# Own part of each graph state moved into the dense tiles, edge part added by an accumulating scatter

### Which function is being tuned?

```python
def gcn_layer(x, W, b, src, dst, num_nodes):      # src, dst: the edges, then one loop for each node
    deg = segment_sum(ones, dst, num_nodes)
    dinv = where(deg > 0, rsqrt(deg), 0.0)
    msg = (x @ W)[src] * (dinv[src] * dinv[dst])[:, None]
    return segment_sum(msg, dst, num_nodes) + b

h = maximum(_layernorm(x), 0.0)
h = gcn_layer(h, W1, b1, ...); h = gcn_layer(h, W2, b2, ...); h = gcn_layer(h, W3, b3, ...)
x = x + h
h = maximum(_layernorm(x), 0.0)
W = zeros((256, 256)).at[src, dst].set(edge_weight)   # only edges with both ends below 256 land in it
return x + h @ W
```

### What does the change do?

The dense part scales each row by kappa = deg^-1.5 of its own node ahead of the matrix product, which is the part of the result that comes from the node itself. The passes now sum over edges only. Pass 1 no longer gathers the destination rows nor keeps them in `own_x`; it makes four indirect gathers a step instead of six. In passes 2 and 3 the plain rows of the sources are loaded in order from `plain`, gathers fetch only the states of sources that have one (other indices are out of bounds and are dropped), and VectorE adds the two under a mask (`combine`). Pass 3 scales its product on ScalarE and adds it to the dense part's rows in `out` by a scatter with `compute_op=ALU.add`; entries that hold no row go to spare rows behind the last node. Each step's scatter waits until that of the step before has landed. States are laid out as `(p u) r` instead of `(u p) r`, and `vout` is written by VectorE instead of ScalarE. The table is laid out by groups of four nodes, and the preamble's running sums are made by VectorE.

```diff
 # GpSimd, pass 1
-                    wait_past(pool, ox_st[p], 16 * i)
                     for u in range(2):
-                        gather(tg[:, p, u, :], node_table, idx_ends_sb[:, s, u:u + 1], tg_ld[p])
-                    for j in range(4):
-                        gather(xe[:, p, j, :], x, idx_ends_sb[:, s, j:j + 1], xe_ld[p])
+                        gather(tgs[:, 2 * s + u, :], node_table, idx_tab[:, s, u:u + 1], tg_ld[p])
+                    for u in range(2):
+                        gather(xe[:, p, u, :], x, idx_ends_sb[:, s, u:u + 1], xe_ld[p])
 # GpSimd, passes 2 and 3
                     for u in range(2):
-                        gather(msg[:, p, u, :], states[0:2 * T, :] if k == 2 else states, slots[:, col, u:u + 1], v_ld[p])
+                        gather(msg[:, p, u, :], V[k - 1], idx_slots[:, col, u:u + 1], v_ld[p], slot_bound)
 # GpSimd, pass 3
+                    wait_past(pool, out_sc[(p - 1) % SLOTS], 32 * ((t + SLOTS - 1) // SLOTS))
                     pool.wait_ge(fin_ready, t + 1 + 4)
                     for u in range(2):
-                        pool.indirect_dma_start(out=out, out_offset=bass.IndirectOffsetOnAxis(ap=scat[:, p, u:u + 1], axis=0),
+                        pool.indirect_dma_start(out=out, out_offset=bass.IndirectOffsetOnAxis(ap=idx_out[:, t, u:u + 1], axis=0),
                                                 in_=osb[:, p, u, :], in_offset=None, bounds_check=node_bound,
-                                                oob_is_err=False).then_inc(out_sc[p], 16)
+                                                oob_is_err=True, compute_op=ALU.add).then_inc(out_sc[p], 16)
 # SyncE
-                if kd["edge"][2] == 3:
-                    load_own_x(s - 2, back(i, p, 2)[1])
+                sp.dma_start(pm[:, p, :, :], plain[rows, :].rearrange("(p u) r -> p u r", p=P)).then_inc(p_ld[p], 16)
...
-                sp.dma_start(own[:, p, :, :], V[k - 1][rows, :].rearrange("(u p) r -> p u r", p=P))\
+                sp.dma_start(own[:, p, :, :], V[k - 1][rows, :].rearrange("(p u) r -> p u r", p=P))\
 # VectorE, dense and pass 1
-                        for j in range(4):
+                        for j in range(2):
                             last = v.bn_stats(st[:, 4 + j, :], xe[:, p, j, :])
...
+                if dense:
+                    last = v.tensor_tensor(rs[:, q, 0:4], rs[:, q, 0:4], kappa[:, bass.ds(s, 1), :]
+                                           .rearrange("p a j -> p (a j)"), ALU.mult)
 # VectorE, passes 2 and 3
+            def combine(s, i, p, k):
+
+                dve.wait_ge(v_ld[p], 32 * (i - GS + 1))
+                dve.wait_ge(p_ld[p], 16 * (i - GS + 1))
+                for u in range(2):
+                    t = bass.ds(2 * in_pass(s, k) + u, 1)
+                    last = v.scalar_tensor_tensor(pm[:, p, u, 0:D + 1], msg[:, p, u, 0:D + 1], mask[:, t],
+                                                  pm[:, p, u, 0:D + 1], ALU.mult, ALU.add)
+                last.then_inc(m_ready, 1)
...
+                        for u in range(2):
+                            t = bass.ds(2 * in_pass(s, k) + u, 1)
+                            last = v.tensor_scalar(S[:, p, u, :], drow[:, p, u * P:(u + 1) * P], colf[:, t], weight[:, k - 2, t],
+                                                   ALU.is_equal, ALU.mult)
 # VectorE, update: pass 1, then passes 2 and 3
-                        last = v.scalar_tensor_tensor(t1[:, q, u, 0:D + 1], hd[:, p, u, 0:D + 1],
-                                                      rs[:, q, 10 + u:11 + u], ps, ALU.mult, ALU.add)
+                    v.tensor_copy(aux1[:, bass.ds(2 * s, 2), :], pairs[q][:, :, D:R]).then_inc(aux1_done, 1)
+                    v.tensor_copy(vout[:, p, :, :], pairs[q][:, :, 0:R]).then_inc(sums_used, 1)
...
-                        last = v.tensor_tensor(t1[:, q, u, 0:D + 1], ps, own[:, p, u, 0:D + 1], ALU.add)
+                    last = v.scalar_tensor_tensor(to, pse[2 * q + u][:, 0:D + 1], deg[:, k - 2, tile(u)],
+                                                  own[:, p, u, 0:D + 1], ALU.mult, ALU.add)
 # ScalarE: update is dropped; pass 1, then pass 3
-                    for j in range(4):
-                        to = msg[:, p, j, 0:D] if j < 2 else hd[:, p, j - 2, 0:D]
-                        a.activation(to, xe[:, p, j, :], ACT.Relu, scale=rs[:, q, 4 + j:5 + j], bias=nb[:, q, 4 + j:5 + j])
+                    for j in range(2):
+                        a.activation(msg[:, p, j, 0:D], xe[:, p, j, :], ACT.Relu, scale=rs[:, q, 4 + j:5 + j],
+                                     bias=nb[:, q, 4 + j:5 + j])
...
+                    for u in range(2):
+                        last = a.activation(osb[:, p3, u, :], mm[p3 % 2][:, u * D:(u + 1) * D], ACT.Copy,
+                                            scale=q5[:, bass.ds(2 * in_pass(s - 3, 3) + u, 1)])
+                    last.then_inc(fin_ready, 1)
```

More of the change, by code:

```diff
@@ L36 @@
 HI = NP_ // P
-HC = (HI + P - 1) // P
 HALF = HI // 2
@@ L64, in gnn @@
         node_table = nc.dram_tensor("node_table", (NP_, 2), F32).ap()
-        own_x = nc.dram_tensor("own_x", (TILES * P, D), F32).ap()
         cells = nc.dram_tensor("cells", (D * D, 1), F32).ap()
         key_rows = nc.dram_tensor("key_rows", (HT, P), F32).ap()
-        states = nc.dram_tensor("states", (3 * T, R), F32).ap()
-        V = [None, states[0:T, :], states[2 * T:3 * T, :]]
-        plain = states[T:2 * T, :]
+        V = [None, *(nc.dram_tensor(f"V{k}", (T, R), F32).ap() for k in (1, 2))]
+        plain = nc.dram_tensor("plain", (T, R), F32).ap()
         ident = sb("ident", [P, P])
@@ L123, in gnn @@
         rep = sb("rep", [P, 3, STEPS, 2])
[L124 to L127, removed]
+        tgs = sb("tgs", [P, TILES, 2])
+        mask = sb("mask", [P, TILES])
+        colf = sb("colf", [P, TILES])
+        weight = sb("weight", [P, 2, TILES])
+        aux1 = sb("aux1", [P, TILES, 2])
+        aux2 = sb("aux2", [P, TILES])
+        deg = sb("deg", [P, 2, TILES])
+        degroot = sb("degroot", [P, TILES])
+        work = sb("work", [P, 8, TILES])
+        q5 = sb("q5", [P, TILES])
+        al_all = sb("al_all", [P, TILES, 2])
         xin = sb("xin", [P, SLOTS, 4, D])
@@ L145, in gnn @@
         nb = sb("nb", [P, 2, 8])
-        inv = sb("inv", [P, 2, 2])
-        xe = sb("xe", [P, SLOTS, 4, D])
-        tg = sb("tg", [P, SLOTS, 2, 2])
+        xe = sb("xe", [P, SLOTS, 2, D])
         msg = sb("msg", [P, SLOTS, 2, R])
-        hd = sb("hd", [P, SLOTS, 2, R])
         drow = sb("drow", [P, SLOTS, 2 * P], I32)
         S = sb("S", [P, SLOTS, 2, P])
[L154 to L157, removed]
+        al = sb("al", [P, 2, 2, 2])
         tT = sb("tT", [P, 2 * DC * P])
         aT = sb("aT", [P, 2 * P])
-        scat = sb("scat", [P, SLOTS, 2], I32)
-        bank = [ctx.enter_context(nc.psum_tensor(f"bank{i}", [P, 512], F32)) for i in range(8)]
+        lower = [ctx.enter_context(nc.psum_tensor(f"bank{i}", [P, 512], F32)) for i in range(4)]
+        pairs = [ctx.enter_context(nc.psum_tensor(f"pair{i}", [P, 2, 512], F32)) for i in range(2)]
+        rows_a = sb("rows_a", [P, 2 * SLOTS * 2 * R])
+        rows_b = sb("rows_b", [P, (SLOTS + 2) * 2 * R])
+        slot_rows = SLOTS * 2 * R
+        by_slot = {"u": 2, "r": R}
+        pm = rows_a[:, 0:slot_rows].rearrange("p (s u r) -> p s u r", **by_slot)
+        vout = rows_a[:, slot_rows:2 * slot_rows].rearrange("p (s u r) -> p s u r", **by_slot)
+        own = rows_b[:, 0:slot_rows].rearrange("p (s u r) -> p s u r", **by_slot)
+        t1 = rows_b[:, slot_rows:slot_rows + 4 * R].rearrange("p (s u r) -> p s u r", **by_slot)
+        lb, ta, half = (rows_a[:, k * HI:(k + 1) * HI].rearrange("p (s j) -> p s j", j=4) for k in range(3))
+        run = rows_a[:, 3 * HI:3 * HI + 2 * (P + DENSE)].rearrange("p (k n) -> p k n", k=2)
+        digits = rows_a[:, 0:4 * HT].bitcast(I32).rearrange("p (k n) -> p k n", k=4)
+        ohi = rows_b[:, 0:RING * HALF // 2].bitcast(F16).rearrange("p (j h) -> p j h", j=RING)
+        bank = lower + [pairs[i][:, u, :] for i in range(2) for u in range(2)]
         tp, mm, pse = bank[0:2], bank[2:4], bank[4:8]
@@ L227, in gnn @@
         fin_mm = sem("fin_mm")
-        root_ready = sem("root_ready")
-        slots3_ready = sem("slots3_ready")
+        slots_ready = sem("slots_ready")
+        m_ready = sem("m_ready")
+        deg_ready = sem("deg_ready")
+        degroot_ready = sem("degroot_ready")
+        powers_done = sem("powers_done")
+        al_ready = sem("al_ready")
+        aux1_done = sem("aux1_done")
+        aux2_done = sem("aux2_done")
         fin_ready = sem("fin_ready")
@@ L322, in _ @@
             sp.wait_ge(s_tab, 1)
[L323 to L327, removed]
+            sp.dma_start(node_table.rearrange("(p l) k -> p (l k)", p=P), tab[:, :, :, :].rearrange("p s j k -> p (s j k)"))\
+                .then_inc(s_table, 16)
             def wait(semaphore, value):
@@ L379, in store @@
                         wait(ps_ready, passed)
```

(187 more changed lines are left out.)

208 lines of the change are left out of this document (80 added, 128 removed).

### Where does the old version spend its time?

How to read it: one execution, slowest core, us unless ns; L and a number is a source line. 1 busy time by engine, 2 the same in 40 slices (tenths; PEclk the granted TensorE clock), 3 DMA queues, 4 the chain that set the end, 5 groups by cost and what they waited for, 6 DMA issues and landing times.

```text
span 2084.5 us, 44805 instructions
## 1 busy us (share of the span) xinstructions
PE 1739.3 (83%) x8540; PEld 1360.7 (65%) x8540; DVE 1574.8 (76%) x6394; ACT 1248.3 (60%) x3076; POOL 1170.4 (56%) x1222
## 2 busy tenths in 40 slices
PE   8957778778778877876999999999958888888886
PEld 3346666566656666655888887888846667666665
DVE  9968888888888888885888888888835555555554
ACT  0057888888888888885788877888732222222221
POOL 0067777767777776723333332333337777777775
PEclk9979999999998999998999999999989999999999
DMA  1069999999999999998999999999977777777774
GB/s 27 0 174 303 323 305 316 308 316 303 318 315 307 312 312 305 306 302 243 329 343 336 332 329 331 337 336 337 336 213 218 215 216 218 215 220 220 221 221 133
DMA packets 347420, 560.20 MB, mean 269 GB/s; under 512 B 45509, under 2 KB 265325, under 8 KB 347378
## 3 DMA queue, kind: packets, MB, share of 16 engines
q1 hardware_dynamic: 265490, 405.44, 63.9%
q0 software_dynamic: 54400, 128.11, 20.0%
q10 hardware_dynamic: 27488, 26.23, 4.0%
HBM read 328.01 MB, written 235.25 MB: 270 GB/s over the span
## 4 chain that ended last, share of the span: by engine, by line
DMA 30%; DVE 20%; PE 16%; issue 12%; POOL 11%; ACT 7%; SPq 2%; DVEq 1%; ACTq 0%; POOLq 0%
DMA xin<-in_x 24%; POOL msg L462 6%; POOL out L505 5%; DVE st L645 5%; DMA msg<-states,idx_slots 4%; PE bank L1056 4%; DVE osb L632 4%; PE bank L1073 3%; ACT xn L889 2%; PE bank L1002 2%; DVE st L649 2%; PE bank L1003 2%; DVE t L793 2%; PE bank L1117 1%; ACT msg L953 1%
## 5 line engine op out<-in xcount | busy, mean ns | idle before, releaser
L1056 PE MATMUL bank<-W,hT 128*128 128x256 f32 x3136 | 766.4, 389 | 0.0
L1056 PEld LDWEIGHTS bank<-W,hT 128*128 128x128 f32 x3136 | 613.6, 196 | 94.4 <-issue 2.7
L462 POOL DMA_INDIRECT msg<-states,idx_slots x400 | 388.3, 971 | 503.6 <-PE bank L1073 343.5
L1073 PE MATMUL bank<-msg,S 128*128 128x258 f32 x1200 | 386.9, 405 | 168.4 <-ACT msg L865 121.5
L865 ACT ACTIVATE msg<-bank 1x258 f32<-1x258 f32 x597 | 221.1, 370 | 389.1 <-DMA msg<-states,idx_slots 227.0
L462 POOL DMA_INDIRECT xe<-in_x,idx_ends_sb x400 | 378.8, 947 | 121.9 <-issue 113.3
L889 ACT ACTIVATE xn<-xin,nb,rs 128x256 f32<-128x256 f32 x784 | 406.4, 589 | 59.0 <-DVE nb L724 55.8
L1073 PEld LDWEIGHTS bank<-msg,S 128*128 128x128 f32 x1200 | 214.2, 196 | 247.7 <-issue 130.0
L645 DVE BATCH_NORM_STATS2 st<-xin 128x6 f32<-128x256 f32 x784 | 275.0, 413 | 127.5 <-DMA xin<-in_x 126.6
L462 POOL DMA_INDIRECT tg<-node_table,idx_ends_sb x200 | 189.5, 947 | 210.5 <-DMA node_table<-tab 108.0
L632 DVE TENSOR_TENSOR osb<-bank,xin 128x512 f32<-128x512 f32 x392 | 269.5, 688 | 38.0 <-PE bank L1056 33.0
(11 more groups left out here) (130 smaller groups left out, 1975.0 us busy)
## 6 DMA issues: line engine op xcount, KB each, us to landing
xin<-in_x SPq DMA_DIRECT2D x196, 512.0 KB
out<-osb SPq DMA_DIRECT2D x196, 512.0 KB
states<-vout SPq DMA_DIRECT2D x200, 258.0 KB
own<-states SPq DMA_DIRECT2D x200, 258.0 KB
drow<-in_row_ends SPq DMA_DIRECT2D x300, 128.0 KB
states<-msg SPq DMA_DIRECT2D x100, 258.0 KB, 8.6
own_x<-xe ACTq DMA_DIRECT2D x100, 256.0 KB
xe<-own_x SPq DMA_DIRECT2D x100, 256.0 KB, 3.5
```

What stands on the lines that cost most here:

```text
L462: pool.indirect_dma_start(out=to, out_offset=None, in_=table, in_offset=bass.IndirectOffsetOnAxis(ap=index, axis=0), bounds_check=bound, o ...
L1056: last = t.matmul(mm[k][:, j * D:(j + 1) * D], hT[:, q, k, o:o + P], W123[:, c, :], start=False, stop=j == 1 and c == DC - 1)
L1073: t.matmul(pse[2 * q + u][:, 0:R], S[:, p, u, :], msg[:, p, u, :], start=True, stop=True)\
```

### How long did it take before?

| | us |
|---|---|
| median of 3 runs | 2075.29 |
| lowest and highest | 2074.59, 2076.79 |
| the profiled execution's own time | 2086.2 |
| its span in the profile | 2084.5 |

### What did the forecast say?

It took transfers to bound pass 1, VectorE's work pass 2, and GpSimd's issue with the wait for scatters to land pass 3. The sum was 2075 - 180 + 50 + 115 = 2060 us, range 1950 to 2180.

### Faster or slower?

Run time went up by 6.1%.

| | before, us | changed, us |
|---|---|---|
| median of 4 runs each | 2076.04 | 2203.78 |
| lowest and highest | 2074.59, 2085.72 | 2201.01, 2207.57 |
| the profiled execution's span | 2084.5 | 2205.9 |

The changed kernel is slower: the ratio is 1.0606, with a 95% interval of 1.0568 to 1.0644. The forecast of 2060 us pointed the other way, and the time lies above its range.

What follows compares the result with a forecast made beforehand.

Steps and rivals of the forecast that it cites:

- Pass 3, forecast 115 us more: Pass 3: two gathers, 2.6 us, cannot cover scatters landing 3.75 us after issue; 6.4 us a step, 115 us more.
- Pass 1, forecast 180 us less: Pass 1: 0.51 MB less to move leaves about 1.98 MB, so about 6.2 us a step, 180 us less.
- Pass 2, forecast 50 us more: Pass 2: combining brings VectorE to some 6.05 us of work, 6.35 us a step with waits, 50 us more.
- The preamble: The work ahead of pass 1, taken as even: no change in time.
- The turns: The changeovers between passes, taken as even: no change in time.
- The rival that the forecast named: Pass 3: adding scatter lands 5.5 us after issue; 8.1 us a step, 284 us more, total about 2230; slower given 0.43.

### Why was the prediction wrong?

**The main cause of the slower time is the adding scatter's issue on GpSimd.** A scatter with an add takes about 1.6 us of GpSimd, an overwriting one 1.0 us; pass 3 makes 200 of them, and GpSimd's issues follow one another there with 0.3 us between them. Made overwriting again, the changed kernel took 2080.6 us (on another occasion, but passes 1 and 2 together took 1414 us there and 1415 in the first trace). The kernel before, with nothing changed but an add in its scatter, took 2164.6 us where it had taken 2040.2 on the same chip. The add is not all: without it the changed kernel was still 2.0% slower than the 2040.2 us there. Passes 1 and 2, which took 1414 us in it, took 1398 us in the kernel before on that chip, and pass 3 stayed 23 us above its first trace, most of it in the gathers.

- **Pass 3, forecast 115 us more, measured 149.** The forecast held GpSimd's issue for the limit, rightly, and then priced the change by a wait: two gathers of 2.6 us would not cover a scatter that lands 3.75 us after its issue ends, which made 6.4 us a step. That step failed. GpSimd waited for landings only 11.7 us in a stretch of 350, or 0.2 us a step, and without any such wait the kernel before lost 124 us through the add alone. Where no gathers are left, at the end of the pass, the next pair starts 2.5 to 2.6 us (once 3.9) after the issue of the last scatter ends; within the pass the two gathers and three gaps take 3.1 us, which covers most of it. The failure was to take the new scatter's issue at the old one's 1.0 us: it takes 1.6, and two gathers of 1.08, two scatters of 1.60 and four gaps of 0.30 make 6.56 of the measured 6.67 us. A full queue is not needed for the longer issue: with none of GpSimd's earlier transfers under way an adding scatter still took 1.54 us. That the size came out near is luck and no credit to the mechanism. The page "Perfetto Trace Analysis" of the Trainium skill, in its section on DMA instructions from GpSimd, says that the profiler ends such an instruction when its descriptors are made and not when the data are there. The trace agrees: a gather's data landed 3.7 us after its issue, by the profile, while its own record is 1.05 us. By that rule the added 0.6 us lies in the making of the descriptors and not in the landing.
- **Pass 1, forecast 180 us less, measured 130.** The forecast sized the step by the bytes left, 1.98 MB: as many as a step of pass 2 before, so about 6.2 us. The bytes came true (6.78 us at 292 GB/s are 1.98 MB). What failed is that they set the step: with the other bytes gone, the transfers no longer did. A ring over ScalarE's normalisation, TensorE's transposes and dense half, VectorE's add and four small operations (kappa's among them) takes 6.79 us. In the kernel before, VectorE's order also has that add ahead of the small operations, but there VectorE still waited for loads of `x` (69 us in 600 of pass 1, none after). Taking 0.5 us of VectorE's work off the step left it at 6.78 us; moving the add behind those small operations, with the same work, brought it to 6.40.
- **Pass 2, forecast 50 us more, measured 100.** The mechanism was right: VectorE's work became the limit. With the combine cut to two columns the step fell from 6.96 to 6.40 us. What failed is the size, 6.05 us of work and 6.35 a step; measured were 365.3 / 57.5 = 6.35 us of work and 6.96 a step. By busy time the two combines were priced well (0.86 us a step, forecast 0.84). The forecast left out that the selection matrix is now two operations (0.60 us a step instead of 0.40), and that the update now multiplies by a factor too (0.88 us a step instead of 0.76; 480 ns each instead of 421). The short gaps between VectorE's own operations came to 0.6 us; the forecast had 0.3 and no row for it.
- **The preamble**, left even, cost 2.5 us more up to the first gather. The turns, left even too, are inside the passes' numbers.
- **The sum.** Forecast -180 + 50 + 115 = -15 us; measured by the first starts, 2.5 - 130 + 100 + 149 = +121 us. The rival that the forecast named was an adding scatter landing 5.5 us after its issue, with 2230 us. It came close in time and was not the cause either: the next pair never waited more than 3.9 us after the issue ended.

The gain in pass 1 also differs between measurements of the kernel before. From the first table gather to the first scatter, its passes 1 and 2 took 1445 us in the first trace and 1398 us on the chip where the whole took 2040 us (there in the run with only its scatter changed); most of that lies in pass 1, 836 and 798 us. Those of the changed kernel took 1415 us, and 1414 in the run with its scatter overwriting. So the pass that hung on transfers moved (311 and 330 GB/s), and the ones that hang on engines did not. This is one trace of each, and whether the chip is the reason is not shown.

### What carries over to other kernels?

Where GpSimd's issue is the chain, price every new form of an indirect DMA by its own instruction record before counting its landing. When a change takes away the resource that set a step, look in the timeline for the ring of instructions that returns to itself one step later; its length can be the next limit, as in pass 1 here, and bytes or busy shares do not show it. Sum the work of an engine that is already near 90% busy operation by operation, with the form that each will have.

### What did the runs show of the hardware?

- An adding scatter of 128 rows of 1 KB took 1.60 and 1.66 us of GpSimd (means from 1600 to 1950 us, changed kernel and kernel before), an overwriting one 1.03 and 1.05. It also fills the DMA engines more. These are the rows of the software queue from 1600 to 2000 us (packets, MB, share of 16 engines), first of the changed kernel:

```profile
q0 software_dynamic: 22987, 19.28, 41.1%
```

and then of the one with the overwriting scatter:

```profile
q0 software_dynamic: 14064, 23.50, 18.0%
```

The second has 146 scatters and 148 gathers in that stretch and the first 119 and 120. A pair of scatter and gather thus takes 192 packets with the add and 96 without, and the queue has more than twice the share. In pass 2, where GpSimd issues only gathers, a gather takes 48 packets, so by difference a scatter takes about 47 without the add and 144 with it.
- The page "DMA: Bandwidth & Descriptors" of the Trainium skill, under its rules for kernel authors, says that an accumulating DMA reads its destination and writes it later with nothing holding the bytes in between, and asks for a wait on the earlier one. No run here tests that. In the wait that the change adds for it GpSimd stood 34 us over the whole run (36 waits, the longest 3.9 us), 11 of them in the last four steps, which have no gathers left.
- Gathers with the changed index and a bound took 1.05 us in pass 2, where 0.96 had been usual. Whether the bound, the dropped rows or something else makes the difference was not tried.
